# The first unit's residual sum on GpSimd and its second normalising on ScalarE, in the second chunk of a fused block

## The diff under test

GpSimd computes the first unit's residual sum, after its work of pair 4. VectorE still takes the statistics, and for the first unit computes only the small table `shift` = -mean * rstd (128 x 4). ScalarE normalises the four blocks in four activations with scale `rstd` and bias `shift`, after its exponential of pair 6. Units 1 and 2 are as before.

```diff
+        shift = sb("shift", [P, CB])
 # GpSimd
+            def residual_first():
+                n = UNITS[0][1]
+                g.wait_ge(f_gate, 1)
+                g.tensor_tensor(x_tok[:, 0:n, :], f_e[:, 0:n], x1[:, 0:n], ALU.add).then_inc(f_out, 1)
...
                     if p >= 1:
                         norm(c * NP_ + p - 1)
+                    if (c, p) == (1, 4):
+                        residual_first()
 # ScalarE
+            def norm_mid_first():
+                n = UNITS[0][1]
+                a.wait_ge(shifted, 1)
+                a.wait_ge(f_tps, 1)
+                for k in range(n):
+                    ins_ = a.activation(xh[:, k, :], x_tok[:, k, :], ACT.Identity, bias=shift[:, k:k + 1], scale=rstd[:, k:k + 1])
+                ins_.then_inc(b_xh, 1)
...
                     if p >= 1:
                         exp_s(c, p - 1)
+                    if (c, p) == (1, NP_ - 1):
+                        norm_mid_first()
 # VectorE, in gate(u)
-                d.wait_ge(f_gate, u + 1)
-                d.tensor_tensor(ffn_out(u), f_e[:, at], x1[:, at], ALU.add).then_inc(f_out, 1)
+                if u:
+                    d.wait_ge(f_gate, u + 1)
+                    d.tensor_tensor(ffn_out(u), f_e[:, at], x1[:, at], ALU.add).then_inc(f_out, 1)
...
+            def shift_mid():
+                d.wait_ge(b_mv, 1)
+                d.wait_ge(b_rstd, 1)
+                d.scalar_tensor_tensor(shift[:], mv[:, 0:CB, 0], -1.0, rstd[:, 0:CB], ALU.mult, ALU.mult).then_inc(shifted, 1)
...
                         if p == 6:
-                            norm_mid(0)
+                            shift_mid()
```

More of the change, by code:

```diff
@@ L334, in program @@
             "wf_first wf_next den_a den_d ln_done r_act r_dve z_ps z_ev z_whole g_done g_last o_ps")
-        out_stored = sem("out_stored")
+        out_stored, shifted = sems("out_stored shifted")
         LAST = len(UNITS) + 1
```

## What the kernel has to compute

```python
x = x + local_attention(layernorm(x))    # 16 heads of 64, band of +-16 tokens, relative keys, softmax
x = x + ffn(layernorm(x))                # r * (relu(k)^2 @ Wv), r = sigmoid(mixed x @ Wr), k = mixed x @ Wk
x = x + linear_attention(layernorm(x))   # 16 heads of 8, elu + 1, rotated, numerator over denominator
x = x + ffn(layernorm(x))
```

## The kernel as it stood

| what | before |
|---|---|
| median of 3 runs | 232.61 us (232.45 to 260.81) |
| the profiled execution, its own time | 232.14 us |
| its span (slowest core; all cores 228.2 to 230.3) | 230.3 us |
| busy: PE, DVE, ACT, POOL | 92%, 70%, 60%, 43% |
| chain that ended last: PE, DVE, ACT, issue, POOL | 70%, 11%, 8%, 5%, 4% |
| 100 to 108 us, busy: PE, DVE, ACT, POOL | 6.88, 7.69, 6.96, 3.67 us |
| 108 to 118 us, busy: PE, DVE, ACT, POOL | 6.59, 9.13, 4.13, 5.28 us |

### One profiled run, no edit

One profiled execution on the slowest core, in us unless ns is written; L12 is line 12 of the kernel. 1 busy time (PEld: TensorE's weight loads), 2 busy tenths in 40 slices (PEclk: granted clock), 3 DMA queues, 4 the chain that ended last, 5 costly groups with the idle time before them and its releaser, 6 DMA issues.

```text
span 230.3 us, 4927 instructions; the slowest of 8 cores (228.2 to 230.3 us)
## 1 busy us (share of the span) xinstructions
PE 211.2 (92%) x1948; PEld 145.1 (63%) x1949; DVE 161.5 (70%) x267; ACT 137.6 (60%) x238; POOL 98.4 (43%) x129
## 2 busy tenths in 40 slices
PE   6998999789999999997777999999999999999993
PEld 2674567566688976674566888867554454545651
DVE  6464579786322169979968697976579988888533
ACT  3314488746722138997445484677878988788312
POOL 0091158778557214364446247400648426540000
PEclk9999999999999999999999999999999999999999
DMA  6939899905799000000000002400000000000000
GB/s 103 319 113 262 165 290 335 143 5 188 158 216 177 2 0 3 0 3 0 4 0 3 0 9 80 124 0 0 3 0 0 3 0 3 0 3 0 4 0 23
DMA packets 12694, 15.78 MB, mean 68 GB/s; under 512 B 864, under 2 KB 9600, under 8 KB 12288
## 3 DMA queue, kind: packets, MB, share of 16 engines
q1 hardware_dynamic: 12672, 15.46, 27.0%
HBM read 12.50 MB, written 2.97 MB: 67 GB/s over the span
## 4 chain that ended last, share of the span: by engine, by line
PE 70%; DVE 11%; ACT 8%; issue 5%; POOL 4%; DMA 2%; SPq 0%; DVEq 0%; ACTq 0%
PE ps L826 12%; PE ps L964 11%; PE ps L941 9%; PE ps L768 5%; PE ps L818 4%; PE ps L784 4%; PE ps L765 3%; PE ps L983 3%; PE ps L704 3%; DVE sm L1526 3%; PE ps L734 3%; PE ps L793 2%; ACT kt L1213 2%; DMA arena<-in_fold 2%; POOL sm L558 1%
## 5 line engine op out<-in xcount | busy, mean ns | idle before, releaser
L1681 DVE RECIPROCAL arena<-ps 128x257 f32<-128x257 f32 x23 | 40.6, 1768 | 8.7 <-PE ps L941 8.2
L558 POOL TENSOR_TENSOR sm<-sm,mx 128x512 f32<-128x512 f32 x16 | 16.7, 1045 | 34.6 <-DVE mx L1530 34.6
L826 PE MATMUL ps<-wvo,arena 128*128 128x128 f32 x256 | 31.3, 279 | 0.0
L826 PEld LDWEIGHTS ps<-wvo,arena 128*128 128x128 f32 x256 | 29.4, 192 | 2.6 <-issue 1.3
L941 PE MATMUL ps<-xw,kbuf 32*128 32x257 f32 x256 | 22.9, 425 | 1.7 <-ACT arena L1347 0.6
L1347 ACT ACTIVATE arena<-ps 128x771 f32<-128x771 f32 x23 | 18.7, 813 | 7.4 <-PE ps L941 6.1
L1543 DVE COPY arena<-ps 128x512 f32<-128x512 f32 x16 | 10.8, 678 | 15.1 <-PE ps L818 15.1
L1526 DVE TENSOR_TENSOR sm<-ps,rm 128x512 f32<-128x512 f32 x16 | 17.3, 1079 | 4.7 <-PE ps L784 3.6
L1352 ACT ACTIVATE arena<-arena 128x771 f32<-128x771 f32 x23 | 19.5, 846 | 0.6
L553 POOL TENSOR_TENSOR rm<-rm,mask 128x512 f32<-128x512 f32 x12 | 13.5, 1151 | 13.4 <-DMA rm<-relative 13.4
L768 PEld LDWEIGHTS ps<-xT,band 128*128 128x128 f32 x64 | 11.8, 190 | 11.5 <-issue 4.8
(11 more groups left out here) (188 smaller groups left out, 402.1 us busy)
## 6 DMA issues: line engine op xcount, KB each, us to landing
rm<-relative SPq DMA_DIRECT2D x12, 256.0 KB, 6.3
xw<-normalised SPq DMA_DIRECT2D x4, 512.0 KB, 11.1
relative<-fbuf SPq DMA_DIRECT2D x6, 264.0 KB, 2.3
rest_in<-in_rest SPq DMA_DIRECT2D x1, 1545.5 KB, 14.1
band<-in_band SPq DMA_DIRECT2D x1, 1028.0 KB, 8.8
xw<-rotated SPq DMA_DIRECT2D x8, 128.5 KB, 2.7
rm<-relative SPq DMA_DIRECT2D x8, 128.0 KB, 3.6
arena<-in_value SPq DMA_DIRECT2D x1, 1024.0 KB, 10.5
```

The lines of the kernel that those rows point to most:

```text
L558: g.tensor_tensor(v, v, mx[:, n % 2].unsqueeze(2).broadcast_to([P, CB * 2, WIN]), ALU.subtract).then_inc(sub_done, 1)
L826: mm = t.matmul(ps[:, Y_BANKS[c][k // 2], (k % 2) * P:(k % 2 + 1) * P], zh[:, h, k * P:(k + 1) * P], wvo[:, h, :], start=(h == 0), stop=(h ...
L1681: d.reciprocal(recips(n)[:, ACT_ROWS, :], ps[:, fourth_bank(n), 0:NQ]).then_inc(r_dve, 1)
```

## Timing with the edit

The changed kernel takes 230.36 us (median of 6 runs) against 234.48 us for the kernel before. On 232.6 us that is 2.6 us less, 2.0 to 3.2. The profiled execution took 229.63 us.

A forecast was written before the change was run, and what follows sets the result against it. VectorE was taken to set the pace in the last pairs, with ScalarE limiting the gain: 1.05 + 1.7 = 2.75 us at pair 7's softmax, 2.4 at pair 6's transposes, 232.6 - 2.3 = 230.3 us, between 229.3 and 231.6.

The forecast's parts named there:

- the step that failed: Before pair 6's transposes: ScalarE's four passes, about 1.25 us, limit the gain; they end near 112.1 us, transposes 2.4 us earlier.
- VectorE's relief: Last pairs of the second chunk: VectorE sets the pace, so removing its work starts pair 7's softmax 2.75 us earlier.
- First term, the residual sum: Pair 5: without the residual sum on VectorE, its addition to the scores starts at 103.45 instead of 104.50, 1.05 us earlier.
- Second term, the normalising: Before pair 7's softmax: four passes holding VectorE 1.9 us give way to a table of about 0.2 us, gaining 1.7.
- To the end: From pair 6's transposes on: order unchanged, TensorE nearly always busy, so most of 2.4 us arrives, 2.3 us at the end.
- The chances: Whole kernel's time: faster by over 2% 0.07, within 2% 0.91, slower by over 2% 0.02.
- The feared way to a slower kernel: ScalarE's passes and GpSimd's sum come late, holding back pair 6's evictions and pair 7's exponential; time near 233.3 us.

## Looking back

### Where the prediction held, and the step that failed

The prediction was 230.3 us, between 229.3 and 231.6: VectorE's relief brings pair 7's softmax forward by 2.75 us, ScalarE lets 2.4 of them through to pair 6's transposes, and 2.3 reach the end. The time was 230.36 us. That VectorE's relief is the cause holds; the step by way of ScalarE failed. The figures below are counted, unless said otherwise, from VectorE's score sum of pair 4 (its addition of the relative part to the scores), which stands ahead of all that was changed.

- **The main cause.** In the last pairs of the second chunk VectorE sets the pace. With the work taken from it pair 7's score sum starts 2.54 us earlier after pair 4's (9.97 us instead of 12.51), and the end of the kernel comes earlier by the same 2.54 us (127.59 instead of 130.13). With the two other engines doing the moved work and VectorE doing it once more into spare buffers, the path to the end was back at 130.4 us, and the kernel took 233.24 us, where the kernel before took 233.04 beside it.
- **First term, the residual sum, put at 1.05 us.** With it alone moved, pair 7's score sum came 0.96 us earlier. The term ran from the end of pair 5's scores on TensorE; VectorE starts a little after that end (at 103.60 us of the changed kernel's trace, the scores ending at 102.45 + 1.08 = 103.53), and those 0.07 us were left out. GpSimd took 1.28 us for it, in a gap; its next subtraction began right after pair 5's maximum (104.72 + 0.69 = 105.41, start 105.49).
- **Second term, the normalising, put at 1.7 us.** With it alone moved, pair 7's score sum came 1.58 us earlier. The table that replaces the passes was put at 0.2 us; it took 0.39, and held the next operation 0.31 us, against 1.89 for the passes. Together the two terms were put at 2.75 us and measured 2.54.
- **The step that failed: "What limits this is ScalarE".** Its four passes were put at 1.25 us by extending the 632 and 416 ns of exponentials of 512 and 256 columns down to 128. They took 1.64 us, 482 ns each. Those exponentials had a constant for a scale and none for a bias, and these passes read both per partition from memory. The trace of the kernel before showed what one such operand costs: of two activations of 512 columns, the one that reads its bias (`one`) took 722 ns, against 632.

```profile
L1276 ACT ACTIVATE fbuf<-fbuf,one 128x512 f32<-128x512 f32 x1 | 0.7, 722 | 0.0
L1274 ACT ACTIVATE fbuf<-fbuf 128x512 f32<-128x512 f32 x1 | 0.6, 632 | 0.0
...
L1269 ACT ACTIVATE fbuf<-x_tok,shift,rstd 128x128 f32<-128x128 f32 x4 | 1.6, 482 | 0.0
```

The first two lines are of the kernel before, the last of the changed kernel: line, form and count, busy us and mean ns, idle before. The Trainium skill ("ScalarE: Activation LUTs", section "What ACT_TABLE_LOAD costs") prices an activation at 186 ns plus 0.833 ns per column, 93 ns more for each operand of that kind, and 93 ns less for each that follows another; an estimate by that for the four passes is 4 x 479 - 3 x 93 = 1,637 ns, and the trace agrees (482 ns each, 1.64 us together).
- **The limit that it did not see.** In the changed kernel GpSimd's multiplication of pair 6's probabilities ends at 113.02 + 1.04 = 114.06 us, and TensorE, busy with what waited for ScalarE, is free at 114.16. Two paths end within 0.1 us of each other, so the length of ScalarE's passes hardly matters: with one pass instead of four, 1.16 us less of them, pair 6's transposes moved by 0.03 us. For the same reason the extra 0.39 us of the passes cost almost nothing.
- **Luck in the sum.** The prediction had the passes end near 112.1 us and pair 6's transposes start near 114.2, 2.1 us later. On its scale (0.08 us less than the changed kernel's trace, as pair 4's score sum stood at 100.10 and 100.18) they ended at 112.34 and started at 114.08, 1.74 us later. The passes ended 0.24 us later than put and the step behind them was 0.36 shorter, and so 2.4 us were forecast and 2.51 measured.
- **To the end.** The prediction let 2.4 us at the transposes shrink to 2.3. Nothing was lost: all 2.54 us arrived. The prediction gave the reason, an unchanged order on each engine and a TensorE busy nearly to the end (92% of the span in both kernels); no experiment tested it.
- **The chances** were given against 2%, with 0.91 on less than that. The ratio of 0.989 does lie there, but its interval of 0.9863 to 0.9916 is clear of no change: the sum forecast a gain of 1%, and the chances said nothing of whether there would be one.
- **The feared way to a slower kernel**, both helpers late, did not happen. Right behind its passes ScalarE evicted pair 5's transposes 0.4 us after their end (112.33 against 111.93), and its exponential of pair 7 still came 2.36 us earlier, 13.10 us after pair 4's score sum instead of 15.46.

### What to carry to other kernels

When a chain alternates between engines, and one of them hardly idles in a stretch, the moved work is worth its time on that engine, less the wait that it hid and what replaces it; follow the next operation of that engine, not the busy share. Before naming what limits the gain, look for a second path that ends within a tenth of a microsecond, since shortening the first then brings nothing. For a change of a few microseconds on several cores, count from an event just ahead of the change to the end on every core: here that gave 2.54 us to a few hundredths, where the times of the slowest core left 2.0 to 3.2. Those times also hold what comes ahead of the change: cores of one execution of the changed kernel reached pair 4 between 98.0 and 100.2 us.

### What the runs showed of the hardware that was not expected

**TensorE's clock drops in this stretch on some cores.** Granted clock and busy times of two cores of the same execution of the changed kernel, in stretches of 2 us (columns: stretch, its length, busy us and counts of each engine, then the granted clock, the DMA share and GB/s); core 4 first, then core 2:

```profile
108.00:110.00 2.00, 0.80 (x8) 0.42 (x4) 1.97 (x4) 1.96 (x5) 1.20 (x3) 1.00 0.00 0
110.00:112.00 2.00, 1.73 (x16) 1.57 (x18) 1.37 (x4) 1.69 (x4) 1.85 (x2) 0.78 0.02 4
112.00:114.00 2.00, 2.00 (x14) 1.44 (x12) 1.30 (x3) 0.20 (x1) 1.04 (x1) 0.50 0.00 0
114.00:116.00 2.00, 2.00 (x23) 1.88 (x22) 0.69 (x1) 1.88 (x4) 0.00 (x0) 0.86 0.00 0
...
108.00:110.00 2.00, 1.00 (x11) 0.56 (x8) 1.97 (x4) 1.77 (x5) 1.20 (x2) 1.00 0.00 0
110.00:112.00 2.00, 1.54 (x20) 1.37 (x20) 1.36 (x4) 1.89 (x5) 2.00 (x2) 1.00 0.02 4
112.00:114.00 2.00, 1.93 (x25) 1.45 (x23) 1.45 (x4) 1.17 (x3) 1.09 (x2) 1.00 0.00 0
114.00:116.00 2.00, 2.00 (x16) 1.90 (x17) 1.54 (x3) 0.89 (x2) 0.00 (x0) 1.00 0.00 0
```

Both cores run the same instructions. After TensorE had waited for the softmax (0.80 and 1.00 us busy of 2), core 4 fell to 0.50, the level of 1.2 GHz, for some microseconds, and core 2 stayed at 2.4 GHz. It cost core 4 1.4 us (129.02 us from pair 4 to the end, against 127.6). In the kernel before, cores 6 and 7 fell behind in the same way (131.5 against 130.1).

In the six traces, each of the seven cores whose granted clock over the whole kernel had a mean of 0.995 or less had fallen 1.3 to 1.9 us behind the others by pair 7's transposes.

It happened less often where TensorE's wait of 1.68 us before pair 6's transposes was gone. Of the cores in the runs that the ratios compare and whose clocks were recorded, a mean of 0.995 or less was seen in 60 of 152 in the kernel before, 27 of 56 with the residual sum alone moved, and 27 of 72 with VectorE kept busy, but in 6 of 32 in the changed kernel, 9 of 64 with the normalising alone moved, and none of 24 with one of ScalarE's passes instead of four. Why one core falls and another doesn't is open.

This can be why the sum alone gained less in time (0.6 us) than on its path (0.96). The slowest core of a run took 230.98 us in the mean before and 230.29 with the sum alone moved, 0.69 less; among the cores above 0.995 it took 230.02 and 228.81, 1.21 less. It is not why the single pass came out faster than the changed kernel: there the slowest core took 228.32 and 227.40 us, and among the cores above 0.995 228.15 and 227.40, so that most of the difference remains. With so few runs the sizes are rough.

**GpSimd slows beside VectorE's sum of two buffers.** GpSimd's residual sum took 1.27 to 1.28 us on every core of the changed kernel, and 1.73 to 1.74 on every core where VectorE computed the same sum during its first 0.6 us. The Trainium skill ("GPSIMD Engine Reference", section "Key points") says that GpSimd shares its SBUF interfaces with VectorE, and that they contend where VectorE reads two inputs there; the trace agrees, by 0.45 us here. VectorE's own sum took 1.24 us each time, in the kernel before as well, and each time GpSimd's multiplication was running when it began; its product of the same shape just ahead of it, with one input in PSUM, took 0.65. No run shows VectorE's sum with GpSimd at rest, so how much of its 1.24 us, and with it of the gain, is such contention stays open.
